# First cross-attention with plain fp32 operands and scores as two products of 64 rows

**Profile.** The page is one execution under the profiler, slowest core; times in us unless marked ns, Lnnn a source line. Parts: engine busy times, 40 slices in busy tenths (PEclk is TensorE's granted clock), DMA queues, the critical chain, the costliest instruction groups (busy, mean ns, idle before and its releaser), DMA issues.

```text
span 233.1 us, 3967 instructions
## 1 busy us (share of the span) xinstructions
PE 207.5 (89%) x1482; PEld 164.2 (70%) x1482; DVE 163.9 (70%) x336; ACT 119.8 (51%) x237; POOL 30.8 (13%) x39
## 2 busy tenths in 40 slices
PE   0899979579999999999999998999999876979994
PEld 0758657457767676688877896787777754769992
DVE  2655998999757584438858879996878453376774
ACT  4556767578665665016456278886666213011120
POOL 1269945500000000010000000000000000000000
PEclk9999999799999999999999999999999999599998
DMA  6994000000000000094000000894002700000000
GB/s 201 414 403 167 0 1 4 0 0 3 0 0 3 0 0 3 0 368 174 1 0 1 3 0 0 337 430 180 3 0 54 336 0 0 0 3 0 0 3 24
DMA packets 4034, 18.16 MB, mean 78 GB/s; under 512 B 808, under 2 KB 1712, under 8 KB 2992
## 3 DMA queue, kind: packets, MB, share of 16 engines
q1 hardware_dynamic: 4016, 17.91, 19.6%
HBM read 17.78 MB, written 0.13 MB: 77 GB/s over the span
## 4 chain that ended last, share of the span: by engine, by line
PE 72%; DVE 16%; ACT 5%; issue 4%; DMA 2%; POOL 0%; SPq 0%; DVEq 0%
PE wide L473 13%; PE bank L489 12%; PE wide L561 7%; PE bank L378 7%; PE bank L523 6%; PE bank L561 6%; PE bank L530 3%; DVE kstack L996 3%; PE bank L738 3%; PE bank L396 2%; DVE nmx L1027 2%; PE bank L413 2%; PE bank L556 2%; PE wide L646 2%; PE wide L594 2%
## 5 line engine op out<-in xcount | busy, mean ns | idle before, releaser
L1027 DVE TENSOR_REDUCE nmx<-wide 128x1 f32<-128x1024 f32 x32 | 39.2, 1224 | 15.0 <-PE wide L473 14.8
L803 ACT ACTIVATE prob<-wide,nmx 128x1024 f32<-128x1024 f32 x32 | 35.7, 1116 | 8.6 <-DVE nmx L1027 8.3
L489 PE MATMUL bank<-consts,prob 128*128 128x128 f32 x256 | 33.7, 274 | 1.0 <-ACT vals L782 0.5
L489 PEld LDWEIGHTS bank<-consts,prob 128*128 128x128 f32 x256 | 29.4, 140 | 6.7 <-issue 1.2
L813 ACT ACTIVATE pt<-bank 128x512 f32<-128x512 f32 x32 | 19.1, 595 | 18.3 <-PE bank L489 18.3
L473 PE MATMUL wide<-kstack,qstack_hi 128*128 128x512 f32 x64 | 23.9, 455 | 4.8 <-DVE qstack_lo L1005 2.2
L312 POOL TENSOR_TENSOR sm<-sm,half 128x1 f32<-128x1 f32 x8 | 4.4, 554 | 155.4 <-DVE sm L941 149.1
L1054 DVE COPY pt<-bank 128x512 f32<-128x512 f32 x32 | 21.8, 681 | 4.1 <-PE bank L489 4.1
L473 PE MATMUL wide<-kstack,qstack_lo 128*128 128x512 f32 x64 | 20.5, 402 | 0.0
L561 PEld LDWEIGHTS bank<-zT,wgu 128*128 128x128 f32 x136 | 17.5, 192 | 2.0 <-issue 1.4
L561 PE MATMUL bank<-zT,wgu 128*128 128x128 f32 x136 | 18.0, 276 | 0.8 <-DVE hid L1307 0.7
(11 more groups left out here) (196 smaller groups left out, 377.2 us busy)
## 6 DMA issues: line engine op xcount, KB each, us to landing
wgu<-in_wgu SPq DMA_DIRECT2D x1, 2304.0 KB, 15.8
wdn<-in_wdn SPq DMA_DIRECT2D x1, 2176.0 KB, 7.6
w<-in_w SPq DMA_DIRECT2D x2, 1024.0 KB, 7.5
wgu<-in_wgu SPq DMA_DIRECT2D x1, 2048.0 KB, 9.3
ctx_raw<-in_ctxT SPq DMA_DIRECT2D x3, 512.0 KB, 8.0
wkv_raw<-in_wkv SPq DMA_DIRECT2D x2, 512.0 KB, 6.1
wq<-in_wq SPq DMA_DIRECT2D x1, 1024.0 KB, 7.1
wo<-in_wo SPq DMA_DIRECT2D x1, 1024.0 KB, 11.6
```

The costliest lines, as they stand in the source:

```text
L489: mm = pe.transpose(tr_ps[hf][:, j * P:(j + 1) * P], prob[:, i % 3, kt * P:(kt + 1) * P], ident)
L803: act.activation(prob[:, i % 3], scores(l, i)[:], ACT.Exp, bias=nmx[:, l, i:i + 1], accum_out=sums[:, l, i:i + 1]).then_inc(sem(f"exp{l}"), 1)
L1027: dve.tensor_reduce(nmx[:, l, i:i + 1], scores(l, i)[:], AX.X, ALU.max, negate=True).then_inc(sem(f"nmx{l}"), 1)
```

**Timings so far.**

| what | before |
|---|---|
| time, median of 3 runs | 234.35 us (234.13 to 235.36) |
| span of the profiled execution | 233.1 us |
| PE busy | 207.5 us, 89% of the span |
| DVE busy | 163.9 us, 70% |
| ACT busy | 119.8 us, 51% |
| POOL busy | 30.8 us, 13% |
| PE's share of the chain that ended last | 72% |
| DVE's share of that chain | 16% |

**Reference program.**

```python
q = (latent @ wq.T).reshape(B, S_q, H, D)        # B=2, S_q=64, H=16, D=64
k = (inputs @ wk.T).reshape(B, S_kv, HK, D)      # S_kv=1024, HK=4
v = (inputs @ wv.T).reshape(B, S_kv, HK, D)
q = rmsnorm(q, q_norm_w)
k = rmsnorm(k, k_norm_w)
...
scores = jnp.einsum('bkgqd,bksd->bkgqs', q, k)
attn = jax.nn.softmax(scores.astype(jnp.float32), axis=-1).astype(q.dtype)
out = jnp.einsum('bkgqs,bksd->bkgqd', attn, v)
...
return out @ wo.T
```

**Modification.** The turned keys go to one fp32 tile `kT` and the turned queries to one fp32 tile `qT`, each written by a single ACT copy; the DVE remainders of both are gone. The first layer's score tile is now two fp32 products with 64 contraction rows each, one for each 512 keys: one reads partitions 0 to 63, the other 64 to 127, and they write different PSUM banks. For that, DVE writes the scaled keys of the later 512 of each batch with the two heads of a pair swapped, in two instructions instead of one. The queries already stand on both partition halves. The second layer keeps the four products (`score1`).

```diff
         r_k = region(4 * 4 * B * S)
         kstack = place("kstack", [P, 4, B * S], F32R, r_k)
+        kT = place("kT", [P, 2, B * S], F32, r_k)
...
-        qstack = [new(f"qstack_{x}", [P, B, H0, T], F32R) for x in ("hi", "lo")]
+        r_q = region(4 * B * H0 * T)
+        qT = place("qT", [P, B, H0, T], F32, r_q)
+        qstack = [place("qstack_hi", [P, B, H0, T], F32R, r_q), new("qstack_lo", [P, B, H0, T], F32R)]
...
+        def key_rows(odd, c):
+
+
+            at = D0 * ((odd + c) % 2)
+            return slice(at, at + D0)
...
-                    pe.wait_ge(sem("klo0"), 2 * (p - 1))
+                    pe.wait_ge(sem("kT0"), p - 1)
...
-                pe.wait_ge(sem("q_ready"), n + 1)
+                pe.wait_ge(sem("q_ready"), 2 if n == 0 else H0 // 4)
                 if n >= 2:
-                    pe.wait_ge(sem("q_lo0"), n - 1)
+                    pe.wait_ge(sem("qT0"), n - 1)
...
-            def score(l, i):
+            def score0(i):
                 b, r = divmod(i, TILES // B)
-                if i == 0 and l == 0:
-                    pe.wait_ge(sem("q_lo0"), 4)
-                    pe.wait_ge(sem("klo0"), NKEY)
-                if i == 1 and l == 0:
-                    pe.wait_ge(sem("klo0"), NCTX - 4)
-                if i == 8 and l == 0:
-                    pe.wait_ge(sem("klo0"), NCTX)
-                if i % 8 == 0 and l == 1:
+                if i == 0:
+                    pe.wait_ge(sem("qT0"), 4)
+                    pe.wait_ge(sem("kT0"), NKEY // 2)
+                if i == 1:
+                    pe.wait_ge(sem("kT0"), NCTX // 2 - 2)
+                if i == 8:
+                    pe.wait_ge(sem("kT0"), NCTX // 2)
+                if i >= 2:
+                    pe.wait_ge(sem("exp0"), i - 1)
+                h = 2 * r
+                ft, odd = divmod(h // G0, 2)
+                for c in range(S // CHUNK):
+                    rows_ = key_rows(odd, c)
+                    mm = pe.matmul(scores(0, i)[:, c * CHUNK:(c + 1) * CHUNK], qT[rows_, b, h:h + 2, :],
+                                   kT[rows_, ft, b * S + c * CHUNK:b * S + (c + 1) * CHUNK],
+                                   start=True, stop=True)
+                mm.then_inc(sem("score0"), 1)
+
+            def score1(i):
+
+                b, r = divmod(i, TILES // B)
+                if i % 8 == 0:
                     pe.wait_ge(sem("klo1"), i + 8)
-                if i < 2 and l == 1:
+                if i < 2:
                     pe.wait_ge(sem("q1_lo"), 2 * i + 2)
-                if i >= 2:
-                    pe.wait_ge(sem(f"exp{l}"), i - 1)
+                else:
+                    pe.wait_ge(sem("exp1"), i - 1)
                 h = 2 * r
-                grp = h // 4
                 for part in range(2):
-                    for c in range(S // 512):
-                        mm = pe.matmul(scores(l, i)[:, c * 512:(c + 1) * 512],
+                    for c in range(S // CHUNK):
+                        mm = pe.matmul(scores(1, i)[:, c * CHUNK:(c + 1) * CHUNK],
                                        qstack[part][:, b, h:h + 2, :],
-                                       kstack[:, grp, b * S + c * 512:b * S + (c + 1) * 512],
+                                       kstack[:, h // 4, b * S + c * CHUNK:b * S + (c + 1) * CHUNK],
                                        start=(part == 0), stop=(part == 1))
-                mm.then_inc(sem(f"score{l}"), 1)
+                mm.then_inc(sem("score1"), 1)
...
             def attention(l):
                 for i in range(TILES + 6):
-                    if i < TILES and (l == 1 or i >= 2):
-                        score(l, i)
+                    if l == 0 and 2 <= i < TILES:
+                        score0(i)
+                    if l == 1 and i < TILES:
+                        score1(i)
...
-            def k_hi(m):
-
-
-                p, half = divmod(m, 2)
+            def k_up(p):
+
+
                 act.wait_ge(sem("k_turn0"), p + 1)
-                rows_ = slice(64 * half, 64 * half + 64)
-                act.activation(kstack[rows_, half::2, 2 * p * P:(2 * p + 2) * P],
-                               turn_bank(p)[rows_, :].rearrange("p (h k) -> p h k", h=2),
-                               ACT.Copy).then_inc(sem("khi0"), 1)
+                act.activation(kT[:, :, 2 * p * P:(2 * p + 2) * P],
+                               turn_bank(p).rearrange("p (f k) -> p f k", f=2),
+                               ACT.Copy).then_inc(sem("kT0"), 1)
...
-            def q_hi(n):
+            def q_up(n):
                 act.wait_ge(sem("q_turn0"), n + 1)
                 if n == 0:
                     act.wait_ge(sem("qk_w"), 1)
-                act.activation(qstack[0][:, :, 4 * n:4 * n + 4, :],
+                act.activation(qT[:, :, 4 * n:4 * n + 4, :],
                                (bank_c, bank_d)[n % 2].rearrange("p (b h t) -> p b h t", b=B, h=4),
-                               ACT.Copy, scale=s_("qk_w")).then_inc(sem("q_hi0"), 1)
+                               ACT.Copy, scale=s_("qk_w")).then_inc(sem("qT0"), 1)
...
-                if i >= 5:
-                    k_hi(i - 5)
+                if i >= 5 and i % 2 == 1:
+                    k_up((i - 5) // 2)
...
-                dve.tensor_tensor(kn[:, i % 4].rearrange("p (h d) -> p h d", h=4),
-                                  kv_bank(i)[:, 0:D].rearrange("p (h d) -> p h d", h=4),
-                                  krs[:, i % 2].unsqueeze(2).to_broadcast([P, 4, D0]),
-                                  ALU.mult).then_inc(sem("kn0"), 1)
-
-            def k_lo(m):
-
-                p, half = divmod(m, 2)
-                dve.wait_ge(sem("khi0"), 2 * p + 2)
-                rows_, other = slice(64 * half, 64 * half + 64), slice(64 - 64 * half, 128 - 64 * half)
-                keys = slice(2 * p * P, (2 * p + 2) * P)
-                dve.tensor_tensor(kstack[other, half::2, keys],
-                                  turn_bank(p)[rows_, :].rearrange("p (h k) -> p h k", h=2),
-                                  kstack[rows_, half::2, keys].bitcast(F32),
-                                  ALU.subtract).then_inc(sem("klo0"), 1)
-
-            def q_lo(n):
-
-                dve.wait_ge(sem("q_hi0"), n + 1)
-                out = qstack[1][:, :, 4 * n:4 * n + 4, :].rearrange("p b h t -> p b (h t)")
-                dve.scalar_tensor_tensor(out, (bank_c, bank_d)[n % 2].rearrange("p (b n) -> p b n", b=B),
-                                         s_("qk_w"),
-                                         qstack[0][:, :, 4 * n:4 * n + 4, :].bitcast(F32).rearrange(
-                                             "p b h t -> p b (h t)"),
-                                         ALU.mult, ALU.subtract).then_inc(sem("q_lo0"), 1)
+                src = kv_bank(i)[:, 0:D].rearrange("p (f x d) -> p f x d", f=2, x=2)
+                dst = kn[:, i % 4].rearrange("p (f x d) -> p f x d", f=2, x=2)
+                scale = krs[:, i % 2].rearrange("p (f x) -> p f x", f=2)
+                if i * P % S < CHUNK:
+                    ins = dve.tensor_tensor(dst, src, scale.unsqueeze(3).to_broadcast([P, 2, 2, D0]), ALU.mult)
+                else:
+                    for x in range(2):
+                        ins = dve.tensor_tensor(dst[:, :, 1 - x], src[:, :, x],
+                                                scale[:, :, x].unsqueeze(2).to_broadcast([P, 2, D0]), ALU.mult)
+                        if x == 0:
+                            ins.then_inc(sem("kn_odd0"), 1)
+                ins.then_inc(sem("kn0"), 1)
...
-                if 13 <= i < 17:
-                    q_lo(i - 13)
-                if i >= 6:
-                    k_lo(i - 6)
```

More of the change, by code:

```diff
@@ L582, in _ @@
             k_turn(NCTX // 2 - 2)
-            score(0, 0)
+            score0(0)
             k_turn(NCTX // 2 - 1)
-            score(0, 1)
+            score0(1)
             attention(0)
@@ L853, in _ @@
                 if 12 <= i < 16:
-                    q_hi(i - 12)
-            for m in range(NCTX - 5, NCTX):
-                k_hi(m)
+                    q_up(i - 12)
+            for p in range(NCTX // 2 - 2, NCTX // 2):
+                k_up(p)
             attention(0)
```

**Forecast.** DVE was taken to bound the kernel up to the first scores, PE after the change and in the steady stretch. Gains of 3.3 + 2.3 + 0.7 = 6.3 us gave 228.0 us, range 225.6 to 231.8 us.

**Outcome.** Change in run time: -3.0%.

| | before | changed |
|---|---|---|
| time, median | 234.24 us (4 runs, 233.59 to 235.36) | 227.75 us (4 runs, 227.27 to 230.74) |
| ratio to before | | 0.970, 95% interval 0.966 to 0.974 |
| span of the profiled execution | 233.1 us | 225.3 us |
| profiled execution's own time | not listed apart | 227.27 us |
| PE busy | 207.5 us | 204.0 us |

The ratio leaves out the run of 230.74 us, which was in the slower state (its granted clock was 0.982 over the whole run, where the others had 0.999).

The account below looks back on a forecast made before the run.

Parts of the forecast that it names:

- The first score comes earlier: Stretch up to the first score: DVE loses 11.3 us of work, PE becomes the limit, first score about 3.3 us earlier.
- The ACT tail: Just ahead of the first score: last value copy and last query copy on ACT, put at some 1.3 us.
- The row maxima follow each other without remainders between: First score to third row maximum: four key remainders (2.8 us) go, exponential wait takes over part; 2.3 us gained.
- The steady score tiles: Steady stretch, bounded by PE: new score tile 1.07 us against 1.12, so 14 tiles give 0.7 us.
- The other way, that the row halves don't overlap: Score tiles: 1.8 us instead of 1.12, 14 lose 9.5 us, total 238.2 us; slower by over 0.5% given 0.10.
- the first term: Stretch up to the first score: forecast gain of 3.3 us.
- the third: Steady stretch of 14 score tiles: forecast gain of 0.7 us.

**Why the prediction was right.**

The main cause: DVE was the limit ahead of and during the first scores, and the change takes twenty subtractions off it, sixteen remainders of keys and four of queries, 14.1 us of work at 0.69 and 0.74 us each. Put back alone into the changed kernel, they took it from 230.14 us (228.22 to 231.84) to 235.82 us (234.88 to 237.80) in the same set of runs, where the kernel before took 234.57. The new way of multiplying doesn't contribute: with the old four products in its place the kernel was faster, 227.38 us, and the stretch of the change 1.6 us shorter.

Point by point:

- **The first score comes earlier.** The prediction took the 17.47 us that PE was busy in the 22.1 us ahead of the first score as the new limit, added 1.3 us of ACT copies and forecast 3.3 us; measured are 4.68 (22.48 us from the second key transpose before, 17.80 now). The mechanism held: DVE was busy for 20.02 of 22.10 us before and for 11.39 of 19.10 after, and PE follows its own work until 38.03 us. The term was too small because PE needed less than its busy time before. Without the gaps the same products are busy for 16.5 us: behind a gap four key transposes count 0.63 us of the chain, in the stream 0.44. Of the 16.5 us, 0.9 run beside the last ACT work, so that 15.6 us stand ahead of it. The ACT tail was put at 1.3 us and took 1.8.
- **The row maxima follow each other without remainders between.** From the first score to the third row maximum the forecast gain was 2.3 us, since the last four key remainders, 2.8 us, go and the wait on the exponential takes over part. Measured: 7.50 us before, 4.87 now, 2.63 won. The mechanism held. Part of this gain is the clock: before, PE stood idle for 2.2 us ahead of the first score, and from 44 to 47 us its granted clock was 0.50, the lower of the two levels (1.2 GHz of 2.4), so the first score took 2.09 us. Now PE is idle for 0.9 us there, the clock stays at 1.00, and the first score takes 1.15 us; the old four products took 1.23 us at that clock. The prediction didn't name that.
- **The steady score tiles.** Forecast was a gain of 0.7 us, from 1.07 against 1.12 us a tile. Measured from the third row maximum to the output projection was a loss of 1.71 us, 0.88 of it from the seventh score on. This step failed, and it failed in sign. The tile itself was right, 1.06 us. The prediction put the price of a change of layout into the score tile alone and not into the transposes behind it, which rose from 0.87 to 1.02 us. With 128-row products in the place of the 64-row ones they fell back to 0.87 us, with rounded products as with plain fp32, and with the rounded ones the stretch from the third row maximum fell back to 46.17 us (46.18 before, 47.89 in the changed kernel). A steady tile of score, transposes and value products went from 1.12 + 0.87 + 1.01 = 3.00 us to 1.06 + 1.02 + 1.01 = 3.09 us. The first tiles, which have no value products, lost more: with the old products score and transposes took 0.93 to 1.07 and 0.87 us there, with the new ones 1.06 and 1.02.
- **The other way, that the row halves don't overlap.** It didn't come true: two plain fp32 products over all 128 rows took 1.91 us a tile and the kernel 239.06 us in one run; the two halves of 64 rows take 1.06.
- **The sum.** Forecast 3.3 + 2.3 + 0.7 = 6.3 us; on the stretch of the change the terms came out as 4.68 + 2.63 - 1.71 = 5.60. Between the medians it was 6.5 us in the first set of runs and 4.4 in the second. That 228.0 us forecast and 227.75 measured lie so close is luck: the first term was 1.4 us too small, the third 2.4 too large, and part of the time won lies behind the attention, where no instruction was changed. That late part took 132.71 us with a full clock from 190 to 210 us, 133.45 to 133.75 in four profiles with 0.91 there, and 134.93 in the kernel before with 0.83. It goes with the clock, but no run changed the clock alone, so this stays argued; and one run of the kernel before took 236.10 us with a granted clock of 1.00, so not all of the scatter is the clock.

**What to carry to other kernels.**

A change that makes a product plainer can win by what it takes off another engine, even where the product itself gets dearer: cost the operands' preparation and the product apart, each on the engine that is the limit at that time. When a product takes another row or column layout of the array, price the group behind it as well as the product. In this kernel the price could be read beforehand: in the kernel before, the same transposes took 0.87 us behind scores and, at its end, 1.02 us right behind the value products (at 89.80 us), which use 64 columns.

**What the runs showed of the hardware.**

A change between 128 rows by 128 columns and a layout with 64 rows or 64 columns cost PE 0.15 to 0.2 us in three comparisons: eight transposes took 0.87 us behind 128-row products and 1.02 behind 64-row products or value products; plain fp32 scores of 128 rows 1.72 us behind transposes and 1.91 behind value products; value products 0.86 us behind the products that spread the reciprocals of the row sums, which have the same 64 columns, and 1.01 behind transposes. The 64-row scores took 1.06 us behind either, a change in both cases. The rounded scores of 128 rows fit less evenly, 0.93 to 1.07 us behind transposes and 1.12 behind value products. The weight loads fit: the first load of the transposes starts 0.39 us before the scores end in the kernel before (78.04 us, scores to 78.43) and 0.07 us before it in the changed one (69.28 us, scores to 69.35). The kernel before had two such changes in a steady tile, the changed one has three.

Two plain fp32 products over 64 rows each, one on either half of the rows, run side by side: their records start 0.01 us apart, and a score tile, which is one such pair and four records, took 1.06 us. The value products, whose halves are of 64 columns, start in pairs in the same way (88.71 us in the kernel before).

The Trainium skill, in TensorEngine Tiling (Array Packing), section Tiling Modes, says that a change of the tiling mode drains TensorE and that different tiles work in parallel. The traces agree with the second: two 64-row products took 1.06 us where two of 128 rows took 1.72 to 1.91. Of the first they show the price, 0.15 to 0.2 us a change, and not the drain itself.
